# Vision tower on one core: expert products from rounded high and low parts, and a new order of the last steps

### What does this kernel compute?

```python
# h: (4, 257, 256), normalised; every product in float32
logits = h @ gate_w + gate_b                       # 8 experts
p = softmax(logits); chosen = top_2(p)
shared = swiglu(h @ sw1 + sb1) @ sw2 + sb2         # 256 -> 2*256 -> 256
routed = sum(p[e] * (swiglu(h @ rw1[e] + rb1[e]) @ rw2[e] + rb2[e]) for e in chosen)
out = x + shared + routed
# swiglu(a, b) = silu(a) * b
```

### Which lines change?

- Gate, shared expert and routed experts use three `fp32r` products in place of each `f32` product. The activations are split into high (ACT copy) and low (DVE subtraction) parts; in the tile loop this adds a subtraction for the gathered rows and one for the hidden rows, and the copy of the hidden rows moves from DVE to ACT.
- The nine experts' weights no longer go straight from memory to their places: each (768 KB) is loaded into one of two staging buffers, copied to its high part on ACT, and subtracted to its low part on POOL (the shared expert and experts 1 to 3) or DVE (the last five). Each load waits until the piece two before it has been taken apart.
- The steps of the last two batches stand in a list written out by hand (`TAIL`) instead of by `AT`.
- The bias products read 128 rows instead of 40 (`bh`, `onr`, `one` are 128 rows high).

```diff
@@ walk
+TAIL = [("split", SHARED + 4), ("low", SHARED + 4), ("split", SHARED + 5), ("cwT", 2), ("sa", 0), ("sb", 0),
+        ("ls", 1), ("rk", 2), ("eb", 2), ("ln", 3, 3), ("xt", 3, 3), ("gl", 3), ("gate", 3), ("low", SHARED + 5),
+        ("split", SHARED + 6), ("cwT", 3), ("sd", 0), ("rk", 3), ("eb", 3), ("low", SHARED + 6),
+        ("split", SHARED + 7), ("ls", 2), ("sa", 1), ("sb", 1), ("tot",), ("ls", 3), ("tab",), ("low", SHARED + 7),
+        ("split", SHARED + 8), ("sa", 2), ("sb", 2), ("pick",), ("low", SHARED + 8), ("sd", 1), ("sa", 3), ("sb", 3),
+        ("sd", 2), ("sd", 3)]
+PLACE = {step: 160.0 + 0.25 * n for n, step in enumerate(TAIL)}
@@ SyncE
-                for e in range(3) if step[1] == 0 else range(3, NE + 1):
-                    sp.dma_start(home(e, 0, EXPERT), experts[e]).then_inc(s_we if e else s_shared, 16)
+                sp.dma_start(stage[:, p % 2, 0:n], experts[p - SHARED]).then_inc(s_stage[p % 2], 16)
@@ TensorE
-                        ins = pe.matmul(u[:, m, 0:TP], home(0, at, 128), XM[:, b, c], start=c == 0, stop=c == 1)
+                    ins = exact(u[:, m, 0:n], wh[:, a:a + 128], wl[:, a:a + 128], xh[:, c], xl[:, c], c == 0, c == 1)
...
-                        ins = pe.matmul(dst, es[:, b % 2, c, tok(t)], home(0, 4 * D + D * c, D), start=False, stop=c == 1)
+                        ins = exact(dst, ehh[:, b % 2, c, tok(t)], ehl[:, b % 2, c, tok(t)], wh[:, a:a + D], wl[:, a:a + D],
+                                    False, c == 1)
...
             pe.matmul(dst, one[:, t % 4, :], bh[:, 0:2 * D], start=True, stop=False)
-            pe.wait_ge(tx_ok, t + 1)
+            pe.wait_ge(tx_hi, t + 1)
             for c in range(2):
-                ins = pe.matmul(dst, xst[:, t % 2, c], Wall[:, 2 * D * c:][:, bass.ds(at, 2 * D)], start=False, stop=c == 1)
+                wh, wl = weights_of(at, 2 * D * c, 2 * D)
+                pe.matmul(dst, xsh[:, t % 2, c], wh, start=False, stop=False)
+                pe.matmul(dst, xsh[:, t % 2, c], wl, start=False, stop=False)
+            pe.wait_ge(tx_lo, t + 1)
+            for c in range(2):
+                wh, _ = weights_of(at, 2 * D * c, 2 * D)
+                ins = pe.matmul(dst, xsl[:, t % 2, c], wh, start=False, stop=c == 1)
...
-                ins = pe.matmul(dst, hst[:, t % 2, c], Wall[:, 4 * D + D * c:][:, bass.ds(at, D)], start=False, stop=c == 1)
+                wh, wl = weights_of(at, 4 * D + D * c, D)
+                pe.matmul(dst, hsh[:, t % 2, c], wh, start=False, stop=False)
+                pe.matmul(dst, hsh[:, t % 2, c], wl, start=False, stop=False)
...
-        pe.wait_ge(s_we, 16 * NE)
+        pe.wait_ge(w_lo, N_PIECES)
@@ VectorE
+            elif kind == "low":
+                p = step[1]
+                _, hi, lo, n = piece(p)
+                dve.wait_ge(w_hi, p + 1)
+                dve.wait_ge(w_lo, p)
+                dve.tensor_tensor(lo, stage[:, p % 2, 0:n], hi.bitcast(F32), ALU.subtract).then_inc(w_lo, 1)
...
-            dve.tensor_scalar(one[:, t % 4, :], cc("ones")[0:40, :], own[:, t:t + 1], None, ALU.mult).then_inc(one_ok, 1)
+            dve.tensor_scalar(one[:, t % 4, :], cc("ones"), own[:, t:t + 1], None, ALU.mult).then_inc(one_ok, 1)
```

More of the change, by code:

```diff
@@ L69, in homes @@
 def homes():
-    ffn = 24 * TP + 96 + 2 * NC * D
+    pair, ffn = 2 * EXPERT, 24 * TP + 96 + 2 * NC * D
     first = 2 * EXPERT + 2 * 8 * D
     end = first + ffn + 36 * TP + 2 * NC * D + 256 + 128
-    return ([end, end + EXPERT, end + 2 * EXPERT, 0, EXPERT]
-            + [first + EXPERT * e for e in range(4)])
-N_PIECES = 6
+    return [0, first, first + pair, pair] + [end - pair * e for e in (4, 3, 2, 1)]
+N_PIECES = 5 + 1 + 1 + NE
 PIECES = [("lat", "v0"), ("o0", "o0"), ("r", "fv"), ("q1", "k1"), ("v1", "o1")]
+SHARED = len(PIECES) + 1
+ON_POOL = SHARED + 4
 C_COLS = {}
@@ L187, in timetable @@
     yield AT["tot"], ("tot",)
+    yield AT["tot"], ("tab",)
     yield AT["pick"], ("pick",)
@@ L191, in timetable @@
         yield AT[f"W{p}"], ("split", p)
-    for n in range(2):
-        yield AT[f"L{n}"], ("load", n)
+    for e in range(NE + 1):
+        yield AT[f"E{e}"], ("split", SHARED + e)
+    for e in range(4, NE + 1):
+        yield AT[f"low{e}"], ("low", SHARED + e)
+TAIL = [("split", SHARED + 4), ("low", SHARED + 4), ("split", SHARED + 5), ("cwT", 2), ("sa", 0), ("sb", 0),
[5 more added lines that the diff above has]
+PLACE = {step: 160.0 + 0.25 * n for n, step in enumerate(TAIL)}
 def walk():
-    for _, step in sorted(timetable(), key=lambda entry: entry[0]):
+    for _, step in sorted(timetable(), key=lambda entry: PLACE.get(entry[1], entry[0])):
         yield step
@@ L272, in tower @@
     sb(g0, "room_x", [128, 4 * NC * D - 6 * D])
[L273 to L276, removed]
+    one = sb(g0, "one", [128, 4, SLOTS], F32R)
+    sb(g0, "room_n", [128, 2 * NC * D - 4 * SLOTS])
+    xsh = sb(g0, "xsh", [128, 2, 2, SLOTS], F32R)
+    xsl = sb(g0, "xsl", [128, 2, 2, SLOTS], F32R)
+    hsh = sb(g0, "hsh", [128, 2, 2, SLOTS], F32R)
+    hsl = sb(g0, "hsl", [128, 2, 2, SLOTS], F32R)
     g0.close()
@@ L374, in tower @@
     gm_.close()
+    pair = 2 * EXPERT
     size_w = size1 + size3
+    after_ffn = size1 + 2 * pair
     HOMES = homes()
-    gating = HOMES[8] + EXPERT
-    assert HOMES[5] == size1 and HOMES[0] == size_w and 2 * n_f == 2 * EXPERT
+    assert 2 * n_f == pair and size1 == pair + 2 * n_1 and HOMES[1:3] == [size1, size1 + pair]
+    assert HOMES[4] >= after_ffn + 552 and HOMES[7] + pair == size_w
     g4 = ExitStack()
-    sb(g4, "room_p", [128, 2 * n_f])
+    sb(g4, "room_p", [128, 2 * pair])
     esl = sb(g4, "esl", [128, 2, D])
     gsl = sb(g4, "gsl", [128, 2, D])
-    sb(g4, "room_q", [128, gating - 2 * n_f - 4 * D])
+    sb(g4, "room_q", [128, after_ffn - 2 * pair - 4 * D])
     gt = sb(g4, "gt", [TC, NC, NE * NE])
@@ L393, in tower, with home @@
     gr = sb(g4, "gr", [TC, 8])
-    RB = sb(g4, "RB", [TC, 2 * NC, SLOTS])
     g4.close()
-    assert gating + 552 + 2 * NC * SLOTS <= size1 + sizeA
     gm, gs, gr = (x[:, 0:NC] for x in (gm, gs, gr))
-    Wall = sb(ctx, "Wall", [128, size_w + 3 * EXPERT])
-    def home(e, a, n):
+    Wall = sb(ctx, "Wall", [128, size_w], F32R)
+    def home(e, a=0, n=EXPERT):
         return Wall[:, HOMES[e] + a:HOMES[e] + a + n]
-    bh = sb(ctx, "bh", [40, N_BIAS], F32R)
-    onr = sb(ctx, "onr", [40, TC], F32R)
-    XM = sb(ctx, "XM", [128, B, 2, TP])
+    We = [(sb(ctx, "Wsh", [128, EXPERT], F32R)[:, :], sb(ctx, "Wsl", [128, EXPERT], F32R)[:, :])]
+    We += [(home(e), home(e, EXPERT)) for e in range(NE)]
+    bh = sb(ctx, "bh", [128, N_BIAS], F32R)
+    onr = sb(ctx, "onr", [128, TC], F32R)
+    gwh = sb(ctx, "gwh", [128, 2 * NE], F32R)
+    gwl = sb(ctx, "gwl", [128, 2 * NE], F32R)
+    XMh = sb(ctx, "XMh", [128, 3, 2, TP], F32R)
+    XMl = sb(ctx, "XMl", [128, 3, 2, TP], F32R)
     es = sb(ctx, "es", [128, 2, 2, TP])
+    ehh = sb(ctx, "ehh", [128, 2, 2, TP], F32R)
+    ehl = sb(ctx, "ehl", [128, 2, 2, TP], F32R)
     glf = sb(ctx, "glf", [NE, TP])
@@ L580, in _ @@
                 sp.dma_start(xrows[B * TP:N_OUT], zeros[0:SLOTS]).then_inc(s_clear, 16)
-            elif kind == "split":
+            elif kind == "split" and step[1] < ON_POOL or kind == "low":
                 if loaded < N_PIECES:
@@ L664, in feature_major, with up @@
             return ins
+        def up(u, at, wh, wl, xh, xl, n):
+            for m in range(2):
+                for c in range(2):
+                    a = 2 * D * c + at + 128 * m
+                    ins = exact(u[:, m, 0:n], wh[:, a:a + 128], wl[:, a:a + 128], xh[:, c], xl[:, c], c == 0, c == 1)
+            return ins
         pe.wait_ge(s_wt, 16)
@@ L832, in _ @@
                 b = step[1]
-                pe.wait_ge(a_free, A_NO["xm", b] + 1)
+                if b == 0:
+                    pe.wait_ge(w_lo, len(PIECES) + 1)
+                pe.wait_ge(v_free, FREE_NO["xt", 3, b] + 1)
                 u = unit(step)
                 for c in range(2):
-                    ins = pe.matmul(u[0:NE, 0, 0:TP], cc("gate")[:, NE * c:NE * c + NE], XM[:, b, c], start=c == 0, stop=c == 1)
+                    part = slice(NE * c, NE * c + NE)
+                    ins = exact(u[0:NE, 0, 0:TP], gwh[:, part], gwl[:, part], XMh[:, b % 3, c], XMl[:, b % 3, c], c == 0, c == 1)
                 ins.then_inc(a_full, 1)
@@ L881, in _ @@
                 if step == ("sa", 0):
-                    pe.wait_ge(s_shared, 16)
-                pe.wait_ge(a_free, A_NO["xm", b] + 1)
+                    pe.wait_ge(w_lo, SHARED + 1)
+                pe.wait_ge(v_free, FREE_NO["xt", 3, b] + 1)
                 u = unit(step)
-                for m in range(2):
-                    for c in range(2):
-                        at = 2 * D * c + 128 * m + (D if kind == "sb" else 0)
-                        ins = pe.matmul(u[:, m, 0:TP], home(0, at, 128), XM[:, b, c], start=c == 0, stop=c == 1)
-                ins.then_inc(a_full if kind == "sa" else v_full, 1)
```

(58 more changed lines are left out.)

80 lines of the change are left out of this document (43 added, 37 removed), and 6 rows, old and new, of the table AT.

### Where does the old version spend its time?

One profiled execution on the slowest core, in us unless ns is written; L12 is line 12 of the kernel. 1 busy time (PEld: TensorE's weight loads), 2 busy tenths in 40 slices (PEclk: granted clock), 3 DMA queues, 4 the chain that ended last, 5 costly groups with the idle time before them and its releaser, 6 DMA issues.

```text
span 553.6 us, 7171 instructions
## 1 busy us (share of the span) xinstructions
PE 449.4 (81%) x2468; PEld 313.8 (57%) x2468; DVE 264.7 (48%) x638; ACT 219.6 (40%) x450; POOL 177.6 (32%) x266
## 2 busy tenths in 40 slices
PE   4376379779899798968659999979977899999980
PEld 3164256456555554837458997859655455555540
DVE  5723675735565557373654464675554222222210
ACT  0222225646345456467446846633300122222220
POOL 9822331213121621031224011232101246656551
PEclk9857678969657856877687999977987999999995
DMA  8328342332303130000040026000000223433435
GB/s 225 106 77 152 105 144 79 60 60 79 60 1 60 54 59 1 2 1 0 1 171 2 2 102 260 20 11 10 20 19 30 72 53 57 67 66 59 66 37 87
DMA packets 16888, 35.11 MB, mean 63 GB/s; under 512 B 2100, under 2 KB 12900, under 8 KB 16028
## 3 DMA queue, kind: packets, MB, share of 16 engines
q1 hardware_dynamic: 12038, 27.31, 18.1%
q0 software_dynamic: 4816, 7.35, 8.1%
HBM read 24.96 MB, written 11.86 MB: 67 GB/s over the span
## 4 chain that ended last, share of the span: by engine, by line
PE 27%; DVE 10%; issue 7%; POOL 7%; DMA 6%; ACT 4%; POOLq 0%; DVEq 0%; ACTq 0%
PE unit L621 4%; DMA second_sum<-Y,idb 3%; PE unit L622 3%; PE unit L623 3%; PE unit L888 3%; PE unit L901 3%; POOL xs L1283 2%; DMA tower_out<-Y,idb 2%; POOL second_sum L1304 2%; POOL tower_out L1304 2%; PE unit L922 1%; DVE st L1332 1%; DVE xm L1455 1%; PE unit L790 1%; PE unit L865 1%
## 5 line engine op out<-in xcount | busy, mean ns | idle before, releaser
L1412 DVE TENSOR_REDUCE mx<-unit 86x2 f32<-86x514 f32 x96 | 63.8, 686 | 36.9 <-PE unit L717 36.2
L1101 ACT ACTIVATE P<-unit 86x516 f32<-86x516 f32 x96 | 55.1, 588 | 31.0 <-PE unit L734 30.7
L717 PE MATMUL unit<-Kst,Qst 128*86 128x258 f32 x192 | 53.9, 381 | 12.3 <-DVE mx L1412 4.8
L734 PE MATMUL unit<-Qst,Kst 128*86 128x258 f32 x192 | 51.5, 362 | 11.8 <-DVE mx L1412 8.1
L717 PEld LDWEIGHTS unit<-Kst,Qst 128*86 128x86 f32 x192 | 30.4, 202 | 41.0 <-ACT P L1101 16.6
L922 PE MATMUL unit<-Wall,xst 128*128 x96 | 47.6, 618 | 0.0
L734 PEld LDWEIGHTS unit<-Qst,Kst 128*86 128x86 f32 x192 | 32.0, 201 | 22.6 <-DVE mx L1412 13.1
L744 PE MATMUL unit<-P,Vt 86*32 86x258 f32 (+1 forms) x384 | 42.2, 528 | 2.4 <-DVE of L1434 1.8
L1665 DVE TENSOR_TENSOR gsl<-unit,esl 128x256 f32<-128x256 f32 x24 | 10.2, 425 | 65.4 <-ACT esl L1186 65.4
L648 PE MATMUL unit<-cst,xn 86*128 86x86 f32 x96 | 12.4, 278 | 31.5 <-ACT xn L1011 27.7
L1255 POOL TENSOR_TENSOR dre<-den,rec 128x258 f32<-128x258 f32 x16 | 12.0, 750 | 80.5 <-ACT rec L1047 80.5
(11 more groups left out here) (266 smaller groups left out, 1082.8 us busy)
## 6 DMA issues: line engine op xcount, KB each, us to landing
Wall<-experts SPq DMA_DIRECT2D x9, 768.0 KB, 7.2
qk_scratch<-qh SPq DMA_DIRECT2D x8, 258.0 KB, 2.5
qk_scratch<-ql SPq DMA_DIRECT2D x8, 258.0 KB, 2.5
Qst<-qk_scratch SPq DMA_DIRECT2D x8, 258.0 KB
Kst<-qk_scratch SPq DMA_DIRECT2D x8, 258.0 KB
stage<-weights SPq DMA_DIRECT2D x3, 512.0 KB, 3.7
xps<-patches SPq DMA_DIRECT2D x4, 338.6 KB, 10.2
second_sum<-zeros SPq DMA_DIRECT2D x1, 1160.0 KB, 5.7
```

Source lines behind the costliest of these rows:

```text
L717: ins = pe.matmul(u[0:TC, j, 0:TP], Qst[i % 3][:, h, tok(n // 4)], Kst[i % 3][:, h, :], start=True, stop=True)
L734: ins = pe.matmul(u[0:TC, j, 0:TP], Kst[i % 3][:, h, tok(t)], Qst[i % 3][:, h, :], start=True, stop=True)
L1101: act.activation(P[:, g, k:k + 2, :], u[0:TC, :, 0:TP], ACT.Exp, scale=HD ** -0.5).then_inc(a_free, 1)
L1412: dve.tensor_reduce(mx[:, i % 2, n // 4, a:a + 2], u[0:TC, :, 0:T], AX, ALU.max).then_inc(v_free, 1)
```

### How fast was the old version?

| | before |
|---|---|
| median of 3 runs | 555.9 us (554.54 to 557.53) |
| profiled execution, its own time | 555.55 us |
| its span | 553.6 us |
| PE busy | 449.4 us (81%) |
| DVE busy | 264.7 us (48%) |
| ACT busy | 219.6 us (40%) |
| POOL busy | 177.6 us (32%) |
| mean granted PE clock | 0.829 |

### Did it help?

Faster: a run takes 1.3% less time than it did.

The changed kernel took 549.02 us (median of 16 runs, 543.85 to 554.14), the kernel before 555.45 us (median of 16, 553.47 to 558.42). The ratio is 0.9869, with a 95% interval of 0.9839 to 0.9899: faster by 1.3%, about 7 us, where 536 us (range 525 to 546) had been forecast. The direction was right and the size was not.

A forecast was written before the change was run, and what follows sets the result against it. The prediction took PE to bound the tile loop. From 555.9 us it subtracted 16 us for the loop and 4 us for the work before it, giving 536 us, range 525 to 546.

The forecast's parts named there:

- The tile loop: Tile loop, bound by PE: period falls from 4.14 to 3.5 us, not under 3.2; over 25 periods 16 us gained.
- transposes and bias products: Other 1.35 us of a tile: 128 rows may spare something, two more waits and computed addresses may cost about as much.
- Ahead of the loop: Before the tile loop: cheaper products save 6 us of PE work; against nine weight splits, 4 us gained in all.
- nine splits: Before the loop: some 1.7 us of ACT and as much of DVE each, five among the last steps, where PE waits.
- the new order: Last steps before the loop: the new order hides part of the splits' cost; no separate size given.
- way to end slower: Late experts, splits delaying DVE routing 20 us or more, loop near 4.0 us: about 570 us; slower by over 0.5%: 0.06.
- GpSimd's splits: Before the loop: POOL's splits stand ahead of the row statistics, counted against the gain without a price.

### Why was the prediction right in direction and wrong in size?

**The main cause.** By the profiled executions the change won 17.3 us in the tile loop, would have won 8.6 us more between the start of layer 1 and the first scatter, and paid 18.6 us there for making the low parts of the eight routed experts' weights. With those subtractions left out (and the high part multiplied twice in their place, so that every product stays) the kernel took 528.06 us, ratio 0.9491 to the kernel before, against 549.02 us and 0.9869 with them: 3.8%, 21 us. The subtractions are 21.1 us of work, three of about 4 us on GpSimd and five of 1.75 us on VectorE. They cost the time in two ways of about equal size. From the start of layer 1 to the first scatter TensorE is idle 26.4 us with them and 16.7 us without, and it is busy 142.9 us with them and 133.8 us without, for as many products, at a granted clock of 0.84 against 0.90.

**The tile loop: right.** The prediction priced a rounded product at 0.12 us for 256 columns and 0.24 us for 512, took a period of 3.5 us for a tile, not under 3.2 us because GpSimd comes close there, and a gain of 16 us. Measured were 0.12 and 0.23 us, a period of 3.18 us in place of 4.15 us, and 17.3 us from the first scatter to the final addition. The bound moved as named: GpSimd issues scatter (1.58 us), gather (0.99 us) and two gaps of 0.3 us, and waits for nobody. TensorE's own need fell further than the prediction had it: transposes and bias products, which it left at 1.35 us a tile, take 0.85 us now. Bias products over 128 rows take 0.32 and 0.20 us where those over 40 took 0.43 and 0.31 us from start to start, and the transposes ahead of them 0.19 and 0.14 us in place of 0.32 and 0.31 us; as TensorE no longer sets the pace, the part of this that goes below 3.18 us is not gained. That 16 us came so close to 17.3 us is partly two errors that cancel: the period fell by 0.97 us and not by 0.64 us, but at the ends of the loop it fell by less, so that over the 23 steps from the first scatter to the last it fell by 0.75 us on average.

**Ahead of the loop: the step that failed.** The prediction counted some 1.7 us of ScalarE and as much of VectorE for each of nine splits (taking an expert's weights apart into high and low parts), let the new order hide part of it, and came to 4 us gained in all. Measured from the start of layer 1 to the first scatter were 10.0 us lost. The sizes on ScalarE and VectorE were about right (1.47 and 1.75 us). Wrong was the judgement that waiting time of TensorE there means room for them. In the kernel before, TensorE waited 7.4 us from 400 to 440 us for another engine, all of it for VectorE, whose chain of short routing steps (softmax, ranks, places) it needs; the new work sits in that same queue. In the changed kernel VectorE is busy 18.5 of the 20 us from 420 to 440, and from the start of layer 1 to the first gather TensorE waits 15.1 us for it, against 6.4 us before and 4.8 us without the subtractions. The sum also held the granted clock as it was; it fell from 0.90 to 0.84 in this stretch. The prediction's own way to end slower had named this, splits that hold up the routing steps on VectorE by 20 us or more, but joined it to late loads and a loop stuck near 4.0 us, and gave 0.06 to ending slower; the first part came true almost in full (18.6 us), the other two did not.

**GpSimd was not a free place either.** The prediction named GpSimd's splits only as standing ahead of the row statistics, without a price; those of experts 1 to 3 take 3.85 to 4.51 us each. In the trace a VectorE product over 24 elements a row beside such a split takes 3.46 us instead of 0.18, and about 8 us of VectorE's time are lost so in all. By the Trainium skill, page "SBUF — State Buffer", section "Who interferes with whom", a VectorE instruction with two inputs in SBUF contends with a GpSimd instruction that reads SBUF; the trace agrees, since the reduction and the reciprocal just ahead, with one input, took their usual 0.17 us. That this was the whole cause was tested and fell: with the three subtractions moved to VectorE none of its operations was stretched beside them any more, and the kernel took 548.14 us (ratio 0.9863, interval 0.982 to 0.9906), as before the move. On either engine the work took VectorE's time, and cost about the same.

**Hardly the staging.** A part of the prediction's way to end slower was that each load waits for the split two pieces back. With the same amount of subtraction put behind the signal that frees the staging buffer, 3.4 of the 3.8% came back (ratio 0.9827). The engines' time is most of the cost; 0.4%, not to be told from nothing, is left for the chain of loads.

**Not the new order.** With all steps sorted by their positions again the kernel took 551.47 us (ratio 0.9892, interval 0.9834 to 0.9951), the same within the measurement. That the new order hides part of the splits, on which the prediction counted, is not shown by it.

**A wait that was not foreseen.** The new order puts the shared expert's results of batches 1 to 3 last, so their base rows, three writes of 258 KB, are issued within 8 us (439.6 to 447.4 us) and the last lands at 460.9 us. The first scatter needs them all. ScalarE needs the first two writes before its first copy in the loop. With the writes of batches 1 to 3 and these waits left out the kernel took 543.21 us, ratio 0.9751: 6.6 us that the prediction did not have. In the trace 5.7 us of it are part of the 10.0 us lost ahead of the first scatter. The wait stays in the run without subtractions too (8.4 us), so it comes on top of the 18.6 us, and the 8.6 us won are what is left after it.

**Put together** for the profiled executions: +3.4 us before layer 1, in work that was hardly changed and that varies by more than that from run to run, +10.0 us from there to the first scatter (8.6 us gained, 18.6 us paid), -17.3 us after it: -3.9 us, and the spans differ by 3.8 us.

**What stays open.** How the 21 us divide between GpSimd's three and VectorE's five: with only VectorE's left out, four executions lay between 530.99 and 542.54 us, and by all four GpSimd's part is the larger, by the two faster ones VectorE's. And how much of TensorE's 9.0 us of longer busy time is the clock's: from 400 to 410 us, where TensorE is busy 4.85 of 10 us, the granted clock is 0.50 (the lower level, 1.2 GHz), and 24 small products at 415.99 us take 4.57 us where they take 2.8 us in their other three places; without the subtractions the clock is 1.00 from 400 to 420. The likely order, that waiting for VectorE came first and the lower clock after it, was only read, not isolated.

### What carries over to other kernels?

Where TensorE waits, look at which engine's queue it waits for before taking the gap as room for extra work: work put into that queue lengthens the gap, and here moving it onto GpSimd beside that queue was no cheaper. A longer gap may cost twice, as waiting and as a lower granted clock for the products around it (so the traces read here; it was not isolated); compare busy time for equal numbers of products, not only the gaps. Price a cheaper product together with making its operands; here 21 us of subtractions ate most of the 26 us that the cheaper products gave. And when results are moved to the end of a list, check who needs their transfers landed: three writes bunched in front of the first scatter cost 6.6 us, a quarter of those 26.

### What did the runs show of the hardware?

- VectorE was held not for one GpSimd instruction but, once, for the rest of four in a row: its product started at 377.79 us and ended at 381.25 us, while GpSimd's four pieces ran from 377.36 to 381.21 us. Cutting the subtraction into four did not let it in between. At another place, from 358.6 to 361.8 us, three such operations in turn took 1.03 to 1.10 us instead of 0.35, each about one piece.
- The base rows left slowly: three writes of 258 KB (774 KB), issued over 8 us with gathered rows moving beside them, took from 439.6 to 460.9 us, 21.3 us, about 36 GB/s; the last took 13.5 us.
- In the tile loop, at a granted clock of 1.00, a transpose is followed by a bias product, and that by the products with the weights. With a bias product over 40 rows the distances from start to start are 0.32 and 0.43 us (512 columns) and 0.31 and 0.31 us (256 columns), with one over 128 rows 0.19 and 0.32 us and 0.14 and 0.20 us. The second distance of each pair ends at a product that changed its type too; the first does not. No run changes the height alone.
- With the same products to run (943 and 940) TensorE was busy 142.9 us at a mean granted clock of 0.84 and 133.8 us at 0.90, from the start of layer 1 to the first scatter, with the subtractions and without.
